# Rounded-and-rest row pairs in the constants of relative attention, and wide maxima brought into a row by block transposition and transfers

**Profiler page.** How to read it: one execution, slowest core, us unless ns; L and a number is a source line. 1 busy time by engine, 2 the same in 40 slices (tenths; PEclk the granted TensorE clock), 3 DMA queues, 4 the chain that set the end, 5 groups by cost and what they waited for, 6 DMA issues and landing times. The chain is left out here.

```text
span 2923.2 us, 44497 instructions
## 1 busy us (share of the span) xinstructions
PE 2533.6 (87%) x16712; PEld 1451.9 (50%) x16712; DVE 1832.3 (63%) x3648; ACT 1305.6 (45%) x2521; POOL 448.6 (15%) x1172
## 2 busy tenths in 40 slices
PE   5978888888885888866858999999999999999667
PEld 3446656666663444434435555555555555555343
DVE  5555555555554688857765666666666666666444
ACT  2224444444443166653333555555555555555434
POOL 1323333333333122220000000000000000000000
PEclk9999999999997599988986999999999999999879
DMA  2632033311301323100000000000000000000000
GB/s 104 165 51 38 15 52 52 52 23 30 52 1 29 54 30 38 12 26 1 1 9 1 1 1 1 1 1 1 1 1 1 1 1 1 1 1 1 2 18 13
DMA packets 25692, 64.66 MB, mean 22 GB/s; under 512 B 12681, under 2 KB 13771, under 8 KB 20459
## 3 DMA queue, kind: packets, MB, share of 16 engines
q1 hardware_dynamic: 25484, 61.83, 10.8%
HBM read 30.17 MB, written 9.44 MB: 14 GB/s over the span
## 5 line engine op out<-in xcount | busy, mean ns | idle before, releaser
L1235 DVE TENSOR_REDUCE wide_part<-psum 128x1 f32<-128x512 f32 x1024 | 657.3, 683 | 104.8 <-PE psum L1218 99.5
L535 ACT ACTIVATE wide_probs<-psum 128x512 f32<-128x512 f32 x1024 | 528.8, 604 | 399.8 <-PE psum L1230 399.2
L502 PE MATMUL psum<-wide_probs,X 128*64 128x512 f32 x2048 | 495.7, 605 | 0.0
L1062 DVE TENSOR_REDUCE relative_part<-psum 128x1 f32<-128x512 f32 x360 | 233.1, 687 | 120.3 <-PE psum L1034 62.5
L1218 PE MATMUL psum<-XH,wide_QH 64*128 64x512 f32 x1024 | 241.9, 463 | 28.9 <-DVE wide_part L1235 28.2
L502 PEld LDWEIGHTS psum<-wide_probs,X 128*64 128x64 f32 x2048 | 124.2, 136 | 230.4 <-issue 148.7
L633 POOL TENSOR_TENSOR H<-H,wide_scaled 128x256 f32<-128x256 f32 x64 | 47.3, 740 | 1181.7 <-DVE wide_scaled L574 1181.7
L1226 PE MATMUL psum<-wide_QH,XH 64*128 64x512 f32 x512 | 201.2, 393 | 0.0
L1225 PE MATMUL psum<-wide_QH,XH 64*128 64x512 f32 x512 | 201.1, 393 | 0.0
L1230 PE MATMUL psum<-wide_QH,XL 64*128 64x512 f32 x512 | 200.8, 392 | 0.0
L1229 PE MATMUL psum<-wide_QH,XL 64*128 64x512 f32 x512 | 200.7, 392 | 0.0
(11 more groups left out here) (334 smaller groups left out, 5089.7 us busy)
## 6 DMA issues: line engine op xcount, KB each, us to landing
rel_L<-turned SPq DMA_DIRECT2D x32, 512.0 KB, 11.6
turned<-rconst_staged SPq DMA_DIRECT2D x32, 256.0 KB, 2.4
rel_Q<-rel_R SPq DMA_DIRECT2D x48, 128.0 KB, 5.5
rel_K<-rel_R SPq DMA_DIRECT2D x48, 128.0 KB, 6.3
causal_Q<-turned SPq DMA_DIRECT2D x42, 128.0 KB, 5.0
causal_K<-turned SPq DMA_DIRECT2D x18, 128.0 KB, 6.2
embed_ids<-tokens_dram SPq DMA_DIRECT2D x4, 512.0 KB, 6.0
rconst_turn<-rel_turn_dram SPq DMA_DIRECT2D x1, 2048.0 KB, 9.2
```

What stands on the lines that cost most here:

```text
L502: last = nc.tensor.matmul(m.bank(O_BANK)[g * W:(g + 1) * W, seen:], ops.values_of(i.g, i.y * GROUP + r), probs[(i.cycle * GROUP + r) % AHE ...
L535: nc.scalar.activation(probs[n % AHEAD][:, seen:], m.bank(S0 + n % SBANKS)[:, seen:], ACT.Exp).then_inc(exp_done, 1)
L1062: return nc.vector.tensor_reduce(out, bank, axis=AX.X, op=ALU.max)
L1235: ops.maximum = lambda i, r, bank, out: nc.vector.tensor_reduce(out, bank, axis=AX.X, op=ALU.max)
```

**Starting point.**

- time, median of 3 runs: 2925.68 us (2923.96 to 2926.65)
- profiled execution's own time: 2925.69 us
- span of that execution: 2923.2 us
- TensorE busy: 2533.6 us (87%)
- VectorE busy: 1832.3 us (63%)
- ScalarE busy: 1305.6 us (45%)
- GpSimd busy: 448.6 us (15%)

**Computes.**

```python
# first layer, 4 heads of width 16, 2 sequences of 2048 tokens
q = x @ Wq + bq;  k = x @ Wk + bk;  v = x @ Wv + bv;  p = pe @ Wpos
content = einsum('bshd,bthd->bhst', q + u_bias, k)
position = rel_shift(einsum('bshd,thd->bhst', q + v_bias, p))
ctx = softmax((content + position) / 8) @ v;  out = ctx @ Wout + bout
# second layer, 8 heads of width 64
q = v @ WQ;  k = v @ WK;  val = v @ WV
A = softmax(einsum('bshc,bthc->bsth', q, k) * SCALE, axis=2)
u = einsum('bsth,bthc->bshc', A, val);  out = u @ Wout + bout
```

**Change tried.** In `relative_constants` the weights and the transposed tokens are split into a rounded part and the rest, and each plain float32 product becomes three products of such parts. Tokens are written twice side by side by GpSimd, so that a transposition puts them on rows 0 to 63 and 64 to 127, and two different products run as a pair on the two halves of the rows. Biases move from added rows of the operands to the instructions that read PSUM; the loads are reordered; four clears move from VectorE to GpSimd. In the wide attention "turn" and "place" go: VectorE transposes the maxima in blocks of 32, a transfer stores them to device memory, and two transfers bring them as a row into rows 0 and 64 of the queries. The first scores of a unit wait for those transfers. Cut to its core:

```diff
@@ plan
-            if due and due[now] and (projected or kind != "prep"):
+            if due and due[now] and (projected or kind != "prep") and not (bounced and kind == "turn"):
@@ attend
+        if ops.bounced:
+            @block.sync
+            def _(sp):
+                for i in items:
+                    if i.kind == "rows":
+                        scratch = ops.bounced[i.u % 2]
+                        sp.wait_ge(maxima_ready, i.u + 1)
+                        if i.u >= 2:
+                            sp.wait_ge(row_in, 32 * (i.u - 1))
+                        sp.dma_start(scratch, across[i.u % 2][:].bitcast(F32)).then_inc(bounce, 16)
+                        sp.wait_ge(bounce, 16 * (i.u + 1))
+                        for row in ops.rows(i):
+                            sp.dma_start(row.bitcast(F32).rearrange("o (t q j) -> o t q j", t=QT, j=TURN),
+                                         scratch.rearrange("(o q t) j -> o t q j", o=1, t=TURN)[:, 0:QT]).then_inc(row_in, 16)
...
+                if i.kind in ("scores", "aux_scores") and i.first and ops.bounced:
+                    pe.wait_ge(row_in, 32 * (i.u + 1))
...
+                    if ops.bounced:
+                        if i.u >= 2:
+                            dve.wait_ge(bounce, 16 * (i.u - 1))
+                        nc.vector.tensor_copy(narrow[i.u % 2][:, 0:QT], top[:]).then_inc(row_kept, 1)
+                        dve.wait_ge(row_kept, i.u + 3)
+                        nc.vector.transpose(across[i.u % 2][:].bitcast(F32), narrow[i.u % 2][:].bitcast(F32)).then_inc(maxima_ready, 1)
+                        continue
@@ relative_constants, GpSimd
+                nc.gpsimd.tensor_copy(twice[:].rearrange("p (t r d) -> p t r d", t=PER, r=2), bcast(one, [P, PER, 2, D], 2)).then_inc(doubled, 1)
@@ relative_constants, TensorE, one round
-                nc.tensor.matmul(m.bank(1), wqk[:], XT[k % 2][:], start=True, stop=True).then_inc(made_R, 1)
...
-                        nc.tensor.matmul(m.bank(2 + n), comb[:, n * P:(n + 1) * P], XT[k % 2][:], start=True,
-                                         stop=True).then_inc(made, 1)
...
+                for first in (0, 1):
                     if k:
+                        pe.wait_ge(multiplied, 4 * (k - 1) + 1 + 2 * first)
+                    for j, (w, x) in enumerate(TERMS):
+                        left = wqk[1 + w][upper, :] if first == 0 else comb[w][upper, P:2 * P]
+                        right = comb[w][lower, 2 * first * P:(2 * first + 1) * P]
+                        one = nc.tensor.matmul(m.bank(1 if first == 0 else 3), left, xs[x][upper, :], start=j == 0, stop=j == 2)
+                        other = nc.tensor.matmul(m.bank(2 + 2 * first), right, xs[x][lower, :], start=j == 0, stop=j == 2)
...
+                for j, (w, x) in enumerate(TERMS):
+                    last = nc.tensor.matmul(m.bank(5), comb[w][upper, 3 * P:], xs[x][upper, :], start=j == 0, stop=j == 2)
...
+                    for t in range(j * PER // 3, (j + 1) * PER // 3):
+                        for i, (v, y) in enumerate(TERMS):
+                            last = nc.tensor.matmul(m.bank(6)[:, t * D:(t + 1) * D], xs[y][lower, t * P:(t + 1) * P], wv[1 + v][lower, :],
+                                                    start=i == 0, stop=i == 2)
@@ relative_constants, VectorE
+            def split_tokens(k):
+                dve.wait_ge(copied, k + 1)
+                hi, lo = XS[k % 2]
+                nc.vector.tensor_tensor(lo[:], m.bank(7 * (k % 2)), hi[:].bitcast(F32), ALU.subtract).then_inc(split_X, 1)
...
-                        nc.vector.tensor_tensor(products[p][k % 2][:, r * BANK:(r + 1) * BANK], m.bank(2 + 2 * p + r),
-                                                turn[:, r * S + at:r * S + at + BANK], ALU.mult).then_inc(multiplied, 1)
+                        nc.vector.scalar_tensor_tensor(out[:], m.bank(2 + n), bias[:, n:n + 1], turn[:, r * S + at:r * S + at + BANK],
+                                                       ALU.add, ALU.mult).then_inc(multiplied, 1)
@@ wide_operands
-        ops.place = lambda i: QH[i.g % 2][0:ROWS_M, chunk(i)]
+        ops.bounced = [nc.dram_tensor(f"maxima{k}", [P, TURN], F32).ap() for k in range(2)]
+        ops.rows = lambda i: [QH[i.g % 2][row:row + 1, chunk(i)] for row in (0, D)]
```

More of the change, by code:

```diff
@@ L323 @@
 SLOTS = 3
+TURN = 32
 SBANKS = 4
@@ L339, in __init__, with plan @@
         self.first = self.last = self.diagonal = self.corner = False
[L342 removed]
+def plan(heads, causal, relative, projected, bounced):
     LEAD, PREP, JOIN = 6, 2, 2
@@ L408, in plan @@
             i.n, scores = scores, scores + 2
-            assert ("place", i.u) in of
+            assert ("rows" if bounced else "place", i.u) in of
             masked += 2 if i.diagonal else 1 if i.corner else 0
@@ L417, in plan @@
         of[i.kind, i.u] = i
-    return items, [of["turn", u].n for u in range(heads * CHUNKS)]
+    return items, [] if bounced else [of["turn", u].n for u in range(heads * CHUNKS)]
 def attend(m, tag, heads, W, prepare, probs, dst, causal=False, relative=False):
@@ L433, in attend @@
         maxima = m.sbuf(tag + "_maxima", [P, QT * ROWS_M], F32R, c_)
+        narrow, across = ([m.sbuf(f"{tag}_{n}{k}", [P, TURN], F32R, c_) for k in range(2)] for n in ("narrow", "across"))
         scaled = [m.sbuf(f"{tag}_scaled{k}", [P, QT * D], F32, c_) for k in range(2)]
         aside = [m.sbuf(f"{tag}_aside{k}", [P, 2 * P], F32, c_) for k in range(4)] if relative else None
-        names = ("score_ready slot_ready exp_done masked chosen out_ready outT_done maxima_ready row_step recip_step cleared "
+        names = ("score_ready slot_ready exp_done masked chosen out_ready outT_done maxima_ready row_step recip_step row_kept bounce row_in cleared "
                  "filled added").split()
-        (score_ready, slot_ready, exp_done, masked, chosen, out_ready, outT_done, maxima_ready, row_step, recip_step, cleared,
+        (score_ready, slot_ready, exp_done, masked, chosen, out_ready, outT_done, maxima_ready, row_step, recip_step, row_kept, bounce, row_in, cleared,
          filled, added) = (m.sem(f"{tag}_{n}") for n in names)
@@ L483, in _ @@
                     last.then_inc(slot_ready, 1)
-                if i.kind in ("scores", "aux_scores") and i.first:
+                if i.kind in ("scores", "aux_scores") and i.first and ops.bounced:
+                    pe.wait_ge(row_in, 32 * (i.u + 1))
+                elif i.kind in ("scores", "aux_scores") and i.first:
                     slot_done(pe, turned[i.u])
@@ L543, in _ @@
             nc.vector.memset(maxima[:].bitcast(F32), 0.0).then_inc(cleared, 1)
+            for t in narrow if ops.bounced else ():
+                nc.vector.memset(t[:].bitcast(F32), 0.0).then_inc(row_kept, 1)
             dve.wait_ge(cleared, 1)
@@ L641 @@
 class Operands:
-    projected, load, constants = False, None, ()
+    projected, load, constants, bounced = False, None, (), None
 def causal_constants(m, a, Y, R, Vall, QS, KS, C, mask, q_in, k_in):
@@ L822, in relative_constants @@
     nc, tag = m.nc, m.stage("rconst")
-    K, PER, NB, PAIRS = D + 2, BANK // P, N // BANK, 2
+    PER, NB, PAIRS = BANK // P, N // BANK, 2
+    TERMS = ((0, 0), (0, 1), (1, 0))
     with ExitStack() as c:
[L825 to L828, removed]
+        wqk, wv = ([m.sbuf(f"{tag}_{n}{k}", [P, w], (F32, F32R, F32R)[k], c) for k in range(3)] for n, w in (("wqk", P), ("wv", D)))
+        comb = [m.sbuf(f"{tag}_comb{k}", [P, 4 * P], F32R, c) for k in range(2)]
+        bias_qk, bias = m.sbuf(tag + "_bias_qk", [P, 3], F32, c), m.sbuf(tag + "_bias", [P, 4], F32, c)
+        scale, bout, bv = m.sbuf(tag + "_scale", [P, P], F32, c), m.sbuf(tag + "_bout", [P, D], F32, c), m.sbuf(tag + "_bv", [P, D], F32, c)
@@ L829, in relative_constants @@
         turn = m.sbuf(tag + "_turn", [P, 2 * S], F32, c)
-        XT = [m.sbuf(f"{tag}_XT{k}", [K, BANK], F32, c) for k in range(2)]
-        products = [[m.sbuf(f"{tag}_products{p}{k}", [P, 2 * BANK], F32, c) for k in range(2)] for p in range(PAIRS)]
+        twice = m.sbuf(tag + "_twice", [P, BANK], F32, c)
+        XS = [[m.sbuf(f"{tag}_XS{k}{j}", [P, BANK], F32R, c) for k in range(2)] for j in range(2)]
+        summands = [[m.sbuf(f"{tag}_first{p}{k}", [P, BANK], F32, c) for k in range(2)] for p in range(PAIRS)]
@@ L832, in relative_constants @@
+        second = [m.sbuf(f"{tag}_second{p}", [P, BANK], F32, c) for p in range(PAIRS)]
         staged = [[[m.sbuf(f"{tag}_staged{p}{r}{k}", [P, BANK], F32R, c) for k in range(2)] for r in range(2)] for p in range(PAIRS)]
[L833 to L836, removed]
+        by_head, places = staged[0][0][1][0:D, 0:PAIRS * P].bitcast(F32), staged[0][1][1][0:D, :].bitcast(F32)
@@ new lines, in relative_constants @@
+        by_bias = staged[1][0][1][0:D, 0:PAIRS].bitcast(F32)
```

(160 more changed lines are left out.)

9 lines of the change are left out of this document (5 added, 4 removed).

**Effect.** Faster: a run takes 1.3% less time than it did.

The changed kernel takes 2886.4 us in the median of 4 runs (2883.3 to 2891.4), against 2926.2 us for the kernel before (2924.0 to 2928.7): ratio 0.9867, 95% interval 0.9852 to 0.9882, or 39.8 us less. The profiled execution has a span of 2881.6 us.

A forecast was written before the change was run, and what follows sets the result against it. Both changed stages were taken as bound by TensorE. Savings of 27 us in the constants, 29 us from the turn and 9 us from a wait sum to 65 us, giving 2861 us, range 2842 to 2888 us.

The forecast's parts named there:

- the direction: Whole kernel: the change makes it faster, with a chance of 0.93.
- the turn: Wide attention: four matmuls turning the maxima lie on TensorE's path, 0.46 us a unit; removing them saves 29 us over 64 units.
- The sum: Whole kernel: savings of 27, 29 and 9 us add to 65 us, giving 2861 us.
- Half of the wait for maxima back, 9 us: Wide attention: half of TensorE's 0.28 us wait a unit for VectorE's maxima goes, saving 9 us.
- The row arrives in time: Wide attention: the new row's trip takes about 10 us of the 13.8 us available, so no wait is expected.
- 27 us from the constants: Constants of the relative attention: the stretch falls from 87 us to about 60 us, 27 us less.
- the next limit: Constants: with TensorE far cheaper, VectorE's work near 48 us and 51 us of transfers decide the time.
- 51 us of transfers: Constants: DMA queues busy for 0.59 of 87 us, taken as 51 us for the same bytes.
- 48 us of VectorE work: Constants: VectorE gains eight token splits, loses four clears and stays near 48 us.
- the estimate: Wide attention, the new row's trip: one store and a load at 2.4 and 6.3 us, taken from larger transfers.

**Why the direction and the turn came out as forecast, and the other terms did not.**

**The main cause.** The kernel is 39.8 us faster (2926.2 to 2886.4 us) mainly because TensorE no longer turns the maxima in the wide attention, where it was busy for 886 of 900 us. With that part alone the kernel took 2899.8 us against 2925.1 us, 25.3 us less; in the trace of the whole change the wide attention is 27.0 us shorter. The new constants alone gave 8.9 us.

**The sum: inside its range by luck.** The forecast was 65 us, 27 from the constants, 29 from the turn and 9 from a wait, for 2861 us in a range of 2842 to 2888. In the traces the two stages gave 7.9 and 27.0 us, 34.9 in all. The measured 2886.4 us lies 1.6 us inside the upper edge, and some 5 us of the difference are not from these stages. The last stage, which the change does not touch, took 174.0 us in the profile before and 168.4 us in the one after, and 174.4 us in the changed kernel with two of three products of the constants left out, where its work is the same.

**The turn: right.** The prediction priced its four matmuls at 0.46 us a unit, from their busy time, and took them all as bare, 29 us over 64 units. The timeline shows 0.39 us between the start of the turn and that of the work behind it, and the stage lost 0.42 us a unit. TensorE's only wait there was the same before and after. With the four matmuls done twice in the kernel before, the stage grew by 12.9 us and the time by 17.4 us: the second four cost less than the first, but they too were TensorE's own time on the path, and it is such time that the change freed.

**Half of the wait for maxima back, 9 us: wrong.** TensorE's wait for VectorE's maxima was 13.9 us in 900 us before and 14.1 us after, 0.28 us once in a unit. Taking an instruction of 0.69 us off VectorE each unit did not touch it. The prediction had a wait and a shortened engine and joined them without looking where in a unit the wait falls. It falls where VectorE comes late to the pieces (the rounded scores made for the maxima alone), after 1.84 us of idle time until ScalarE has rounded the next queries; these 1.84 us are in both traces.

**The row arrives in time: right.** Its trip was given about 10 us of 13.8 us. The loads of the row were issued from 1.7 us after the transposition began, and TensorE shows no wait for them. When they landed is not in the profile.

**27 us from the constants: the term that failed most, by 19 us.** TensorE's work did fall, from 87.0 to 48.5 us in the same stretch, and the next limit did decide, as the prediction said. But it took that limit from an average: DMA queues busy for 0.59 of 87 us, hence 51 us of transfers that could overlap with everything else. They are not spread like that. After the fourth of the eight rounds the operand loads of the next stage take the queues. From 97 to 109 us these ran at a share of 0.88 and moved only 122 GB/s, and the stores of the fifth round and those after it stood behind them. ScalarE could not round into the fifth round's buffers again until 124.0 us, a wait of 15.1 us that was 7.4 us when TensorE made the rounds 11 us long. With the loads put behind the last store, the wait vanished and the last split started at 121.1 instead of 131.3 us, but the first matmul of the next stage moved from 136.7 to 149.0 us and the kernel took 2900.2 us: in both orders that were run the transfers are work on the path.

The rest of the 19 us lies in a later start and in the rounds. Before the change the last split started at 139.6 us, so even without the stall it came only 18.5 us sooner and not 27. A plain round takes 7.3 us, where VectorE has about 5.3 us of work; the two rounds in which sine tables are also split take 11 us. In a plain round VectorE idles 2.0 us for ScalarE's rounding of the next tokens, which stands in ScalarE's list behind sums that GpSimd makes from VectorE's own products:
```profile
80.33 0.63 ACT L1013 ACTIVATE rconst_staged<-rconst_first 128x512 fp32r<-128x512 f32 x1 [4.32 <-POOL rconst_first L936]
...
82.12 0.58 ACT L1002 ACTIVATE rconst_XS<-psum 128x512 fp32r<-128x512 f32 x1
...
82.73 0.69 DVE L1035 TENSOR_TENSOR rconst_XS<-psum,rconst_XS 128x512 fp32r<-128x512 f32 x1 [2.01 <-ACT rconst_XS L1002]
```
The prediction's 48 us of VectorE work was right (49.5 us measured in the 87 us), but here engines that wait for one another in a ring took longer than the busiest of them. This ring is read from the timeline; no run changed the order of ScalarE's list.

TensorE's work and its lower speed look like a cause. The work is none: with two of the three products left out, 24.2 instead of 40.2 us of it, the next stage began at 136.4 us, against 136.3. For the speed the evidence is weaker: a round whose transposition took 0.66 us took 7.28 us, as did one whose transposition took 1.11 us.

Page "DMA: Bandwidth & Descriptors" of the Trainium skill, section "Issuing engines are not separate DMA queues", says that transfers from any engine run on the same 16 DMA engines and interleave. Here SyncE issues them all, so no run shows that rule across issuing engines; what the trace shows is that loads and stores together filled the queues (share 1.00 from 109 to 124 us). Issuing the stores from another engine was not tried.

**What to carry to other kernels.**

When an engine that fills a stage is relieved, list what else happens in that stretch by time, not by share: here a burst of transfers that the slow engine had covered in part came onto the path, and a mean DMA share of 0.59 said nothing of it. Look for the buffer that will be reused too soon, and for loads of the next stage that stand in the same queue ahead of this stage's stores. In the stage that TensorE filled to 98%, removing its instructions was worth nearly their busy time (27 of 29 us); a shorter list for VectorE took nothing off TensorE's wait. Before a gain is called one, look at the stages that the change does not touch: here one of them differed by 5.6 us between two executions.

**What the runs showed of the hardware that was not expected.**

In the rounds of the constants TensorE stepped by half speed: pairs of 512 columns follow at 0.43 us (62.32, 62.75, 63.17 us), against 0.23 us in the wide attention. It was busy for 4.5 of the 8 us from 57 to 65 us there, with waits between, against 886 of 900. The granted clock of that stretch reads 1.00 all the same, and 0.50 only from 85 to 95 us. Further on, matmuls of 512 columns in these rounds also stepped by 0.23 us (80.98, 81.21, 81.44 us). With two of three products left out the clock reads 1.00 from 57 to 124 us, and matmuls of 512 columns at 62.42 and 62.84 us still step by 0.42. So here the step between matmuls told the speed of that moment and the clock's column did not. The Trainium skill's page "TensorE: Matmul & The Clock Gate", section "Wait — 56ns, not 53.3ns?", puts the step of 512 columns at 426.7 ns at 1.2 GHz; the 0.43 us in the trace agree.

A transfer of 16 KB from SBUF to device memory landed in 1.4 us in the median, where the estimate took 2.4 us from stores of 256 KB. The landing of the row's loads, estimated at 6.3 us from loads of 128 KB, is not in the profile; TensorE never waited for them.
